# Scattering tokens to expert slots by indirect DMA, and moving the next pair's first router

**Profiler page.** One profiled execution on the slowest core, in us unless ns is written; L12 is line 12 of the kernel. 1 busy time (PEld: TensorE's weight loads), 2 busy tenths in 40 slices (PEclk: granted clock), 3 DMA queues, 4 the chain that ended last, 5 costly groups with the idle time before them and its releaser, 6 DMA issues.

```text
span 1679.8 us, 26362 instructions
## 1 busy us (share of the span) xinstructions
PE 1434.8 (85%) x8776; PEld 841.1 (50%) x8776; DVE 973.7 (58%) x3623; ACT 749.0 (45%) x1555; POOL 480.8 (29%) x1187
## 2 busy tenths in 40 slices
PE   2988789988998988888989979889889889888685
PEld 1365447444664466444664456444654447544343
DVE  6041656665665566654664465755566655678772
ACT  1332245543544544543543544634545435446454
POOL 1011132332332232332332332422323322245331
PEclk9999889989999989899999989989999999979888
DMA  6002010100202010110202011010101002020200
GB/s 200 1 1 72 14 39 30 49 30 1 77 11 67 2 48 30 47 32 1 77 2 77 1 39 39 27 52 2 51 27 49 29 1 76 2 83 33 65 14 14
DMA packets 34316, 63.31 MB, mean 38 GB/s; under 512 B 4307, under 2 KB 26886, under 8 KB 29574
## 3 DMA queue, kind: packets, MB, share of 16 engines
q1 hardware_dynamic: 30902, 56.11, 10.6%
q10 hardware_dynamic: 3280, 5.52, 1.0%
HBM read 46.15 MB, written 14.68 MB: 36 GB/s over the span
## 4 chain that ended last, share of the span: by engine, by line
PE 68%; DVE 17%; issue 5%; POOL 3%; ACT 2%; DMA 2%; SPq 1%; POOLq 0%; DVEq 0%; ACTq 0%
PE ps L1112 60%; DVE ps L1078 5%; PE ps L1194 3%; DVE xn L933 2%; PE ps L1124 2%; PE ps L1322 1%; DVE stats L920 1%; POOL dispt L728 1%; DMA krep<-k_out 1%; DVE dispt L1042 1%; PE ps L1311 1%; DVE mv L923 1%; DVE qmax L1078 1%; POOL prob L758 1%; DVE dispt L1050 1%
## 5 line engine op out<-in xcount | busy, mean ns | idle before, releaser
L1078 DVE CUSTOM_DVE_ANT_0 ps<-ps,mask 128x512 f32<-128x512 f32 (+3 forms) x1024 | 489.1, 509 | 336.7 <-PE ps L1112 332.9
L866 ACT ACTIVATE prob<-ps 128x384 f32<-128x384 f32 (+1 forms) x768 | 392.6, 525 | 365.2 <-PE ps L1112 360.7
L758 POOL TENSOR_SCALAR_AFFINE_SELECT prob<-prob 128x128 f32<-128x128 f32 (+1 forms) x768 | 271.7, 358 | 852.3 <-ACT prob L866 848.0
L1112 PE MATMUL ps<-krep,qrep 96*128 96x512 bf16 (+3 forms) x1024 | 280.8, 316 | 61.5 <-DVE qmax L1078 49.3
L1112 PE MATMUL ps<-qrep,krep 99*128 99x512 bf16 (+3 forms) x1024 | 277.4, 313 | 3.6 <-ACT prob L866 3.1
L1112 PEld LDWEIGHTS ps<-krep,qrep 96*128 96x128 bf16 x1024 | 98.4, 101 | 285.8 <-DVE qmax L1078 143.8
L1112 PE MATMUL ps<-dispt,rw_sb 128*128 128x512 f32 x480 | 216.5, 594 | 0.3
L1112 PE MATMUL ps<-prob,vaug 128*9 128x512 f32 (+3 forms) x2048 | 181.2, 450 | 0.0
L1078 DVE DVE_READ_ACCUMULATOR2_ANT qmax<- 128x1 f32 x1024 | 144.3, 141 | 0.0
L1112 PEld LDWEIGHTS ps<-dispt,rw_sb 128*128 128x128 f32 x480 | 88.8, 190 | 96.2 <-issue 91.1
L793 ACT ACTIVATE work<-ps,bias 128x512 f32<-128x512 f32 x60 | 41.2, 687 | 161.0 <-PE ps L1112 161.0
(11 more groups left out here) (171 smaller groups left out, 1811.2 us busy)
## 6 DMA issues: line engine op xcount, KB each, us to landing
qrep<-q_out SPq DMA_DIRECT2D x96, 192.0 KB
krep<-k_out SPq DMA_DIRECT2D x96, 192.0 KB
q_out<-qparts SPq DMA_DIRECT2D x16, 384.0 KB, 2.5
k_out<-kparts SPq DMA_DIRECT2D x16, 384.0 KB, 2.5
ew_sb<-L_ffn_eW ACTq DMA_DIRECT2D x1, 2048.0 KB, 12.7
x<-L_attn_x SPq DMA_DIRECT2D x8, 256.0 KB, 5.0
out<-x SPq DMA_DIRECT2D x8, 256.0 KB, 2.3
rw_sb<-L_ffn_rW ACTq DMA_DIRECT2D x1, 1024.0 KB, 5.6
```

Of the source, the lines that this page charges most:

```text
L758: pool.affine_select(out=v, in_=v, compare_op=ALU.is_ge, fill=0.0, base=0, pattern=blocks_of + [[1, P]], channel_multiplier=-1).then_inc(c ...
L866: act.activation(prob[:, k % PRING, PROB_AT[b]:PROB_TO[b]], bank(B0 + score_bank(k, b), 0, width(b)), ACT.Exp).then_inc(ex, 1)
L1078: ins = dve.tensor_tensor_reduce(out=v, in0=v, in1=mask[:, T - size:T], scale=1.0, scalar=LOWEST, op0=ALU.add, op1=ALU.max, accum_out=qmax ...
L1112: return pe.matmul(o, left, right, start=start, stop=stop, skip_group_check=True)
```

**Starting point.**

| what | value |
|---|---|
| median of three runs | 1688.01 us |
| profiled execution | 1681.5 us, span 1679.8 us |
| TensorE busy (matmul) | 1434.8 us (85%) |
| VectorE busy | 973.7 us (58%) |
| ScalarE busy | 749.0 us (45%) |
| GpSimd busy | 480.8 us (29%) |
| chain that ended last | PE 68%, DVE 17%, issue 5%, POOL 3%, ACT 2%, DMA 2% |
| granted TensorE clock, mean | 0.927 |
| data moved by DMA | 63.31 MB |

**Reference program.**

```python
h = jax.nn.relu(x @ rW1 + rb1)
h = jax.nn.relu(h @ rW2 + rb2)
scales = jax.nn.softmax(h @ rW3 + rb3, axis=-1)
topk_scales, topk_experts = jax.lax.top_k(scales, 2)
e_flat = topk_experts.reshape(B, T * 2)
onehot = jax.nn.one_hot(e_flat, E, dtype=jnp.int32)
pos_excl = jnp.cumsum(onehot, axis=1) - onehot
pos = jnp.take_along_axis(pos_excl, e_flat[..., None], axis=-1)[..., 0]
keep = pos < capacity                     # capacity = 80, E = 8
dispatched = dispatched.at[e_flat, b_idx, pos_c].set(jnp.where(keep[..., None], x_rep, 0.0), mode='drop')
hh = jax.nn.relu(jnp.einsum('ebnc,ech->ebnh', dispatched, eW1) + eb1[:, None, None, :])
eout = jnp.einsum('ebnh,ehc->ebnc', hh, eW2) + eb2[:, None, None, :]
gathered = jnp.where(keep[..., None], eout[e_flat, b_idx, pos_c], 0.0).reshape(B, T, 2, C)
out = jnp.sum(topk_scales[..., None] * gathered, axis=2)
...
x = x + 0.5 * ffn(layernorm(x))
```

**Modification.** Each dispatch now computes a row number for each token and each of its two experts. Eight indirect DMAs, issued by GpSimd (four token tiles, two experts), write rows of 137 floats (128 channels, eight gates, one stamped token number) to a DRAM buffer of 640 slots; tokens over capacity get a row number out of bounds. One DMA fetches the buffer with slots on partitions. TensorE turns the fetched rows for the experts (three steps for a pair). VectorE makes the five chunks of the weighted matrix directly in turned form from the fetched token numbers and gates, between the expert steps. The products with the 0/1 matrix, its weighting and its turning are gone. The stamp differs for each block, so rows left from an earlier block match no token; the buffers are zeroed once at the start. In the prologue the next pair's first norm and router up to the logits are interleaved with the first pair's scatters, where the router stood with the first attention's preparation before. In later windows the second sequence's norm and router are interleaved with the first one's scatters.

```diff
         def dispatch(m, s):
-            return ([("matrix", m, s, 0), ("matrix", m, s, 1), NEXT, ("matrix", m, s, 2), ("matrix", m, s, 3), ("disp", m, s),
-                     ("weight", m, s, 0), ("weight", m, s, 1), ("weight", m, s, 2), NEXT, ("weight", m, s, 3), NEXT])
-
-        def turned(m, s):
-            return [("dt", m, s, c) for c in range(SC)]
+            steps = []
+            for k in range(TOPK):
+                for t in range(NT):
+                    steps += [("send", m, s, k, t), NEXT]
+            return steps + [("fetch", m, s), NEXT]
...
                 steps.append(("f2", m, e))
+                if e % 4 < 3:
+                    steps += [("dt", m, e // 4, c) for c in ((4, 3), (2, 1), (0,))[e % 4]]
...
         prologue = (interleave(experts_norm(0, 0) + router(0, 0), experts_norm(0, 1) + router(0, 1))
-                    + interleave(dispatch(0, 0) + turned(0, 0), dispatch(0, 1)) + interleave(turned(0, 1), experts_norm(1, 0))
-                    + experts(0) + combine(0, 0) + interleave(prepare(0), router(1, 0)[:NC + 2])
-                    + to_logits(1, 0)[NC + 2:] + combine(0, 1) + from_logits(1, 0) + [("rep", 0, 1)])
+                    + interleave(dispatch(0, 0) + dispatch(0, 1), experts_norm(1, 0) + to_logits(1, 0))
+                    + [("xd", 0, 0), ("xd", 0, 1), ("xd", 0, 2)] + experts(0) + combine(0, 0) + interleave(prepare(0), from_logits(1, 0))
+                    + combine(0, 1) + [("rep", 0, 1)])
         MARGIN = 6
         assert NH * 2 - LEAD - MARGIN >= NH - UNIT + TAKE_AT
         lay(FIRST + 4, FIRST + 4 + 4, prepare(1))
         lay(FIRST, needed(2) - MARGIN - 1,
-            dispatch(1, 0) + interleave(experts_norm(1, 1), turned(1, 0)) + router(1, 1)
-            + dispatch(1, 1) + turned(1, 1) + experts(1) + combine(1, 0) + combine(1, 1))
+            interleave(dispatch(1, 0) + [NEXT, ("xd", 1, 0)], experts_norm(1, 1) + router(1, 1))
+            + dispatch(1, 1) + [NEXT, ("xd", 1, 1), ("xd", 1, 2)] + experts(1) + combine(1, 0) + combine(1, 1))
+
         def one_pair(m):
 
-            return (experts_norm(m, 0) + router(m, 0) + dispatch(m, 0) + interleave(experts_norm(m, 1), turned(m, 0))
-                    + router(m, 1) + dispatch(m, 1) + turned(m, 1) + experts(m))
+            return (experts_norm(m, 0) + router(m, 0) + interleave(dispatch(m, 0) + [NEXT, ("xd", m, 0)],
+                                                                   experts_norm(m, 1) + router(m, 1))
+                    + dispatch(m, 1) + [NEXT, ("xd", m, 1), ("xd", m, 2)] + experts(m))
...
+                def fetch(m, s):
+                    sp.wait_ge(sends[s], SENDS * (m + 1))
+                    sp.dma_start(slots[s], sent[s].rearrange("(c p) n -> p c n", p=P)).then_inc(fetched[s], 16)
...
-                def weight(m, s, t):
-                    if t % 2:
-                        return
-                    pool.wait_ge(disp_sb[s], NT * m + t + 1)
-                    if t < NT - 1:
-                        pool.wait_ge(disp_mm[s], (NT - 1) * m + t + 1)
-                    else:
-                        pool.wait_ge(*full("disp", m, s, 1))
-                    d = disp_of(m, s)[:, t, :].rearrange("p (e k) -> p e k", e=E)
-                    pool.tensor_tensor(d, d, gate[s][:, t, :].unsqueeze(2).broadcast_to([P, E, CAP]),
-                                       ALU.mult).then_inc(weighted[s], 1)
+                def send(m, s, k, t):
+                    if k == 0 and t == 0:
+                        pool.wait_ge(rows_in[s], m + 1)
+                        if m:
+                            pool.wait_ge(fetched[s], 16 * m)
+                    pool.indirect_dma_start(out=sent[s], out_offset=bass.IndirectOffsetOnAxis(ap=to_row[s][:, k, t:t + 1], axis=0),
+                                            in_=rows[s][:, t, :], in_offset=None, bounds_check=SLOTS_B - 1,
+                                            oob_is_err=False).then_inc(sends[s], 16)
...
+                    if d < PAIR and l - 1 in EXPERTS_LN:
+                        dve.wait_ge(sends[d], SENDS * (EXPERTS_LN.index(l - 1) + 1))
...
+                    link(dve.tensor_scalar(over[s][:, :, :], pos, float(CAP), NOWHERE, ALU.is_ge, ALU.mult))
+                    dve.tensor_tensor(dest[s][:, :, :], over[s][:, :, :], pos, ALU.add).then_inc(taken[nth["pos", m, s] % 2], 1)
+                    dve.wait_ge(*took("pos", m, s))
+                    link(dve.tensor_tensor(sel[s][:, :, :, :], sel[s][:, :, :, :],
+                                           dest[s][:, :, :].unsqueeze(1).broadcast_to([P, TOPK, NT, E]), ALU.mult))
+                    link(dve.tensor_reduce(row_no[s][:, :, :], sel[s][:, :, :, :], AX.X, ALU.add))
+                    dve.scalar_tensor_tensor(to_row[s][:, :, :], topf[s][:, :, 0:TOPK].rearrange("p t k -> p k t"), float(CAP),
+                                             row_no[s][:, :, :], ALU.mult, ALU.add).then_inc(rows_in[s], 1)
+
+                def slot_owners(m, s):
+
+                    if s == PAIR:
                         return
-                    if t < NT - 1:
-                        dve.wait_ge(disp_mm[s], (NT - 1) * m + t + 1)
-                    else:
-                        dve.wait_ge(*full("disp", m, s, 1))
-                    d = disp_of(m, s)[:, t, :].rearrange("p (e k) -> p e k", e=E)
-                    dve.tensor_tensor(d, d, gate[s][:, t, :].unsqueeze(2).broadcast_to([P, E, CAP]),
-                                      ALU.mult).then_inc(weighted[s], 1)
-
-                def dispatched(m, s):
-                    dve.wait_ge(*full("disp", m, s, 1))
-                    dve.tensor_copy(xd[:, s, SLOTS_B // 2:SLOTS_B],
-                                    bank(room("disp", m, s, 1), 0, SLOTS_B // 2)).then_inc(taken[nth["disp", m, s, 1] % 2], 1)
+                    dve.wait_ge(fetched[s], 16 * (m + 1))
+                    link(dve.tensor_tensor(gate_of[:, :, :], slots[s][:, :, C:C + E], own[:, :, :], ALU.mult))
+                    dve.tensor_scalar(slot_token[:, s, :], slots[s][:, :, C + E], stamp(m), None, ALU.subtract)
+                    link(dve.tensor_reduce(slot_gate[:, s, :], gate_of[:, :, :], AX.X, ALU.add))
+
+                def matrix_chunk(m, s, c):
+                    if c == 1:
+                        dve.wait_ge(*full("xd", m, s))
+                        dve.wait_ge(*full("xd", m, PAIR))
+                    ins = dve.tensor_scalar(dispt[s][:, c, :], tokens[:, :], slot_token[:, s, c:c + 1], slot_gate[:, s, c:c + 1],
+                                            ALU.is_equal, ALU.mult)
+                    if c == 0:
+                        ins.then_inc(matrix[s], 1)
...
-                def dispatched(m, s):
-                    rooms, w = [claim("disp", m, s, i) for i in range(2)], SLOTS_B // 2
-                    for t in range(NT):
-                        pe.wait_ge(disp_sb[s], NT * m + t + 1)
-                        for i in range(2):
-                            ins = mm(bank(rooms[i], 0, w), xn[s][:, t, :], disp_of(m, s)[:, t, i * w:(i + 1) * w], t == 0, t == NT - 1)
-                            if t == NT - 1:
-                                ins.then_inc(filled[nth["disp", m, s, i] % 2], 1)
-                        if t < NT - 1:
-                            ins.then_inc(disp_mm[s], 1)
-
-                def matrix_turned(m, s, c):
-                    pe.wait_ge(weighted[s], NT * (m + 1))
-                    b = claim("dt", m, s, c)
-                    for t in range(NT):
-                        ins = pe.transpose(bank(b, t * P, (t + 1) * P), disp_of(m, s)[:, t, c * P:(c + 1) * P], ident[:, :])
-                    ins.then_inc(filled[nth["dt", m, s, c] % 2], 1)
+                def chunk_turns(name, m, j, chunk):
+                    b = claim(name, m, j)
+                    chunks = [(j, c) for c in range(SC - 1)] if j < PAIR else [(s, SC - 1) for s in range(PAIR)]
+                    for i, (s, c) in enumerate(chunks):
+                        ins = pe.transpose(bank(b, i * P, (i + 1) * P), chunk(s, c), ident[:, :])
+                    ins.then_inc(filled[nth[name, m, j] % 2], 1)
+
+                def slots_turned(m, j):
+                    if j < PAIR:
+                        pe.wait_ge(fetched[j], 16 * (m + 1))
+                    chunk_turns("xd", m, j, lambda s, c: slots[s][:, c, 0:C])
```

More of the change, by code:

```diff
@@ L23 @@
 SC = SLOTS_B // P
+ROW = C + E + 1
+NOWHERE = 8192.0
 NH, HD = 16, 8
@@ L100, in macaron @@
         fold = sb("fold", [P, E])
-        slot_no = sb("slot_no", [P, CAP])
+        own = sb("own", [P, SC, E])
+        token_no = sb("token_no", [P, NT])
+        tokens = sb("tokens", [P, T], mybir.dt.int16)
         expert_no = sb("expert_no", [P, E])
@@ L110, in macaron @@
         LNS = PAIR + 1
-        xn = [sb(f"xn{d}", [P, NT, C]) for d in range(LNS)]
+        rows = [sb(f"xn{d}", [P, NT, ROW if d < PAIR else C]) for d in range(LNS)]
+        xn = [t[:, :, 0:C] for t in rows]
```

(105 more changed lines are left out.)

15 lines of the change are left out of this document (2 added, 13 removed).

**Effect.** New time over old: 1.0079, so slower.

The changed kernel takes 1700.84 us (median of four runs, 1697.28 to 1701.17) against 1686.9 us for the kernel before (median of four runs, 1685.06 to 1688.55): ratio 1.0079, 95% interval 1.0061 to 1.0097. It is 0.8% slower; 1605 us had been forecast. Two changed kernels are compared by their medians, and also by their ratios to the kernel before where that gives another figure.

A forecast was written before the change was run, and what follows sets the result against it. TensorE was taken to set the time (busy 352 of 400 us where the change acts). From 1688 us: less 90, plus 16 of waits and 2 in the prologue, 1616; less 11 of old waits, 1605 us, range 1545 to 1675 us.

The forecast's parts named there:

- TensorE sets the time, so most of the work taken off it becomes time.: Attention, 400 to 800 us: TensorE is busy 352 of 400 us; 80% of the net 113 us removed, 90, is gained.
- 113 us: TensorE work in the dispatches: 126 us of products and slot-matrix turns removed, 13 us of fetched-row turns added.
- A wait of 1 us in front of each dispatch's turns, 16 us in all.: Two or three ticks between last scatter and turns; 1 us of waiting allowed for each dispatch, 16 us.
- The prologue gives back 10 of 12 us, 2 us lost.: Prologue: 16 scatters before the experts add some 12 us; the next pair's router moved into that wait returns 10 us.
- The old waits for the weighted matrix go too, 11 us.: Existing waits for the weighted matrix vanish, taking 11 us off the sum of 1616 us.
- GpSimd may fall behind by the scatters.: GpSimd loses 32 multiplications of 1.4 to 1.7 us, gains 128 scatters, one in a tick for eight ticks; scatter cost unknown.
- The bound of 1.6 us: Beside the cut of 0.33 to 0.42 us, a scatter may hold GpSimd about 1.6 us before it falls behind.
- The forecast's worst case: Scatters hold GpSimd 3 us or more, 180 us exposed, rest of gain lost: about 1710 us; slower by over 0.2%: 0.13.
- VectorE about even.: VectorE loses 64 masks near 0.86 us and 32 weightings near 1 us, gains 80 chunks: about even.

**Why the prediction was wrong.**

The forecast was 1605 us; the kernel takes 1700.8 us where it took 1686.9 us. The main cause: where the matrix products, the turns and the experts' products kept TensorE busy, the changed plan has ten ticks in which data travels through DRAM, and TensorE runs through them and stands still in front of the fetched rows, for 111 us in all. In the attention it is busy for 78 us less and idle for 80.6 us more. The 17.4 us by which the prologue grew then make the kernel slower.

- "TensorE sets the time, so most of the work taken off it becomes time." This is the step that failed. None of it became time. TensorE's busy time fell by 85.9 us, where 113 us had been counted. The work that left it was even more, 141 us less 15 us that were added (time that no other matmul covers): the forecast took the products of one dispatch at 4.56 us, their length in one stretch at the full clock, and in the mean they take 6.1 us. But all other matmuls became 40 us longer at a granted clock of 0.891 against 0.927 (those of the experts' first layer went from 308 to 333 ns each). The strongest evidence is the reverse: with 56 products of 128 x 512, whose results nothing uses, put into the ticks of the scatters the kernel took 1706.0 us (5 to 8 us more, for 31 us more of busy TensorE), and in a version whose second sequence is turned 14 ticks behind its last scatter, not 3, it took 1667.7 us with them and 1669.3 us without. A busy share of 85% over the span says nothing of the ticks from which the work goes.
- "A wait of 1 us in front of each dispatch's turns, 16 us in all." The waits for the fetch are 111 us. For the second sequence of each of the six later windows they are 15 to 16.4 us. In two of them TensorE is 4.7 and 4.9 us ahead of the last scatter, which lands after some 7 us, and the fetch takes another 3.2 us. In the other four the fetch waits in SyncE's order behind the replicating reads of the next attention's queries and keys, is issued some 6 us after the last scatter, and takes 7.4 to 8.1 us. I counted ticks at their mean of 2.0 us, and three of these would have covered a scatter of 2.2 us and a fetch of 3.2 us. But ticks that have lost their side work pass quickly: the ten from the first of these scatters to the turns took TensorE 13 us, 1.3 us each, and the last seven, which hold the attention alone, 0.8 us each. With 11 ticks more between the scatter and the turns the kernel took 1669.3 us, 31.6 us less; the plan then also lays the experts' steps denser.
- Why that was not 100 us: behind this wait stands another. The next attention's queries and keys are laid out through DRAM in the same ticks, and with the first wait gone TensorE waited 73.5 us for the keys, 17.1 us in the changed kernel. Both together are 128.5, 98.6 and 86.7 us with 3, 8 and 14 ticks.
- "The prologue gives back 10 of 12 us, 2 us lost." It lost 17.4 us. The way of the scatters was sized about right (10.3 us later once the router is back in its old place), but the moved router gave nothing back. It could not start in the wait: its normed rows overwrite the rows being scattered, so TensorE stood still for 16.95 us first. It then held up the experts, and it no longer covers the keys' way to the first scores, 9.62 us of idle TensorE. With the router put back alone the first maxima came 7.1 us earlier and the kernel took 1694.2 us, 6.6 us less.
- "The old waits for the weighted matrix go too, 11 us." They did go, but they were 46 us in the attention, and 20 us of waits for the masks went with them. The waits for the fetch ate both.
- "GpSimd may fall behind by the scatters." The bound of 1.6 us was not reached: a scatter takes 1.0 us of GpSimd, 128 us in all. GpSimd's load as such is not the cause: the version with later turns, 1669.3 us, has all the scatters. Its lateness is a part of the wait, the 1.1 to 4.9 us above. The forecast's worst case, about 1710 us, lies near the measured time by luck: it had each scatter hold GpSimd for 3 us or more.
- "VectorE about even." It lost 44 us of busy time (973.7 to 929.8 us): the masks, weightings and copies that are gone had 94 us, and the 80 chunks, at 0.55 us each, have 42 us. It was not what the time waited for.

The replication of queries and keys meets the scatters and the fetch in SyncE's order and in the DMA engines. A last scatter landed after 6.8 us where six transfers of 192 KB each had just been issued, and the median is 2.2 us. How much time that meeting costs by itself was not tried, nor was a kernel in which the fetch is issued ahead of the replicating reads. It is also left open how much of the clock's loss would remain if the waits were gone; the version with later turns still had 0.899.

**What to carry to other kernels.**

Before counting work taken off the busiest engine, look at the stretch of the plan it is taken from, and ask what that work covers: a transfer's way through DRAM gets no shorter with TensorE's work, and ticks without side work pass too quickly to hide it. Ask too what the engine that issues the transfer has to issue first. In a program of fixed order the distance from an issue to its use must be counted in the time of the emptied ticks (here 0.8 to 1.3 us, not the mean of 2.0 us), and when one such wait is moved away, the next transfer in line can take more than half of its place (56 of 98 us here). Work brought forward to fill a wait must be free to start in it: check whose buffers it overwrites, and what it had covered where it stood.

**What the runs showed of the hardware.**

- An indirect scatter of 128 rows of 548 bytes holds GpSimd for 0.97 to 1.18 us, median 0.99 us, and lands 2.2 us after its issue in the median of the 64 whose landing the trace gives. The Trainium skill, "DMA: Bandwidth & Descriptors", section "Anatomy of one DMA — SWDGE (gpsimd) path", gives a fixed 2.0 us and a share by bytes, 2.16 us as an estimate for these 70 KB; the median agrees. Beside the replicating reads the trace has 6.8 and 7.2 us, and there the measurement decides.
- The fetch of 342.5 KB landed 3.1 to 3.9 us after its issue in the eleven cases without replicating reads just ahead of it, and after 7.4 to 8.1 us in the five with six of them ahead.
- Around a wait of 15.0 us that ended at 824.3 us, the granted clock of TensorE was 1.00 from 804 to 810 us, 0.52 in the mean of the 14 us without a matmul, and 0.50 for the 6 us after they resumed; then four turns took 1.11 us, which take 0.64 us at the full clock (at 792.8 us). These are the levels of 1.2 and 2.4 GHz. The Trainium skill, "TensorE: Matmul & The Clock Gate", section "What's actually happening", says that the throttled state is the default and that activity releases it; the trace agrees, with 0.50 without matmuls and 1.00 again from 832 to 836 us, after they had resumed.
- In the version with later turns, 56 products put into the ticks of the scatters raised the mean granted clock from 0.899 to 0.922 (0.899 to 0.908 over four runs without them, 0.912 to 0.922 with them) at no cost in time.
